# The first expert layer: VectorE and ScalarE exchange the order in which they write a chunk

### Which function is being tuned?

```python
gate_scores = softmax(x @ Wg + bg)
topk_scores, topk_idx = top_k(gate_scores, 2)
h  = relu(einsum("bnd,edf->ebnf", x, W1) + b1)     # E=8, D=128, F=512
eo = einsum("ebnf,efd->ebnd", h, W2) + b2
output = sum(topk_scores * take_along_axis(eo, topk_idx))
x = layernorm(x + output)
```

### What does the change do?

VectorE writes the full chunk straight from PSUM (adds the bias, takes the maximum with zero). ScalarE then writes the high part, also from PSUM, with the same function and its output rounded. A bank is free when both have read it. VectorE's own low parts come one chunk later in its order, and its copies of the last but one step's turned probabilities stand behind chunk 1 instead of ahead of chunk 0.

```diff
 # gpsimd
                     if not by_dve(n):
+                        pool.wait_ge(h_full_done, n + 1)
                         pool.wait_ge(h_high_done, n + 1)
                         low_part(nc.gpsimd, n).then_inc(low_by_pool, 1)
 # tensor, hidden(n)
                     if last_of_bank(n) is not None:
                         pe.wait_ge(h_full_done, last_of_bank(n) + 1)
+                        pe.wait_ge(h_high_done, last_of_bank(n) + 1)
 # vector
-                copy_turned(STEPS - 2, 0)
-                copy_turned(STEPS - 2, 1)
-
-                def high_part(n):
-                    dve.wait_ge(h_full_done, n + 1)
-                    if n >= HBUF:
-                        dve.wait_ge(h_used, n - HBUF + 1)
-                    nc.vector.tensor_copy(h_high[:, n % HBUF, :], h_full[:, n % FBUF, :]).then_inc(h_high_done, 1)
-                    if by_dve(n):
-                        dve.wait_ge(h_high_done, n + 1)
-                        low_part(nc.vector, n).then_inc(low_by_dve, 1)
+                def full_part(n):
+                    dve.wait_ge(h_done, n + 1)
+                    if n >= FBUF:
+                        wait_low(dve, n - FBUF)
+                    nc.vector.tensor_scalar(h_full[:, n % FBUF, :], ps[:, h_bank(n), 0:PTOK],
+                                            b1_sb[:, n % CHUNKS:n % CHUNKS + 1], 0.0, ALU.add,
+                                            ALU.max).then_inc(h_full_done, 1)
+                    if by_dve(n - 1):
+                        dve.wait_ge(h_high_done, n)
+                        low_part(nc.vector, n - 1).then_inc(low_by_dve, 1)
...
                     if n < ALL_CHUNKS:
-                        high_part(n)
+                        full_part(n)
+                    if n == 1:
+                        copy_turned(STEPS - 2, 0)
+                        copy_turned(STEPS - 2, 1)
                     if n == 1:
                         norm_heads(PARTS - 2)
 # scalar
                     if n < ALL_CHUNKS:
-                        act.wait_ge(h_done, n + 1)
-                        if n >= FBUF:
-                            wait_low(act, n - FBUF)
-                        nc.scalar.activation(h_full[:, n % FBUF, :], ps[:, h_bank(n), 0:PTOK], ACT.Relu,
-                                             bias=b1_sb[:, n % CHUNKS:n % CHUNKS + 1], scale=1.0).then_inc(h_full_done, 1)
+                        act.wait_ge(h_full_done, n + 1)
+                        if n >= HBUF:
+                            act.wait_ge(h_used, n - HBUF + 1)
+                        nc.scalar.activation(h_high[:, n % HBUF, :], ps[:, h_bank(n), 0:PTOK], ACT.Relu,
+                                             bias=b1_sb[:, n % CHUNKS:n % CHUNKS + 1], scale=1.0).then_inc(h_high_done, 1)
```

### What does the profiler show before the change?

How to read it: one execution, slowest core, us unless ns; L and a number is a source line. 1 busy time by engine, 2 the same in 40 slices (tenths; PEclk the granted TensorE clock), 3 DMA queues, 4 the chain that set the end, 5 groups by cost and what they waited for, 6 DMA issues and landing times.

```text
span 144.3 us, 5063 instructions; the slowest of 8 cores (143.1 to 144.3 us)
## 1 busy us (share of the span) xinstructions
PE 136.8 (95%) x2088; PEld 121.2 (84%) x2088; DVE 104.4 (72%) x242; ACT 99.0 (69%) x229; POOL 74.2 (51%) x81
## 2 busy tenths in 40 slices
PE   7999999999999999999999999999999999999940
PEld 7475768779878989989899898999989999999920
DVE  0087996578349483577936779886997999989952
ACT  4178975998548766487994586469749777796510
POOL 8100532356196939539063016666666677866730
PEclk9999999999999999999999999999999999999995
DMA  4997000022222530000000000000000000001001
GB/s 124 201 327 240 17 5 5 0 80 73 74 72 81 133 90 5 7 0 5 0 5 5 0 0 7 2 5 0 0 2 5 0 0 0 5 0 39 2 0 36
DMA packets 7335, 5.95 MB, mean 41 GB/s; under 512 B 656, under 2 KB 6032, under 8 KB 7312
## 3 DMA queue, kind: packets, MB, share of 16 engines
q1 hardware_dynamic: 7024, 5.23, 12.7%
q10 hardware_dynamic: 288, 0.39, 1.0%
HBM read 5.36 MB, written 0.26 MB: 39 GB/s over the span
## 4 chain that ended last, share of the span: by engine, by line
PE 84%; DVE 7%; issue 4%; ACT 2%; POOL 1%; DVEq 0%; ACTq 0%
PE ps L427 21%; PE ps L410 12%; PE ps L442 10%; PE ps L458 5%; PE ps L590 4%; PE ps L592 4%; PE ps L607 4%; PE ps L591 4%; PE ps L604 4%; PE ps L605 3%; DVE h_high L856 3%; PE ps L366 3%; PE ps L495 3%; PE ps L614 2%; DVE x_sb L868 2%
## 5 line engine op out<-in xcount | busy, mean ns | idle before, releaser
L300 POOL TENSOR_TENSOR h_low<-h_full,h_high 128x256 fp32r<-128x256 f32 x48 | 36.0, 769 | 22.6 <-DVE h_high L856 22.6
L1046 ACT ACTIVATE h_full<-ps,small 128x256 f32<-128x256 f32 x64 | 29.0, 477 | 12.1 <-PE ps L592 11.0
L974 ACT ACTIVATE probs<-ps,neg_max 128x256 f32<-128x256 f32 x64 | 25.1, 479 | 12.6 <-DVE neg_max L804 12.5
L427 PE MATMUL ps<-table,rel_rows 128*32 128x4 f32 (+60 forms) x1024 | 32.3, 275 | 0.3 <-issue 0.3
L427 PEld LDWEIGHTS ps<-table,rel_rows 128*32 128x32 f32 x1024 | 25.0, 110 | 6.3 <-issue 2.4
L804 DVE TENSOR_REDUCE neg_max<-ps 128x4 f32<-128x1024 f32 x15 | 18.4, 1224 | 11.9 <-PE ps L427 11.8
L856 DVE CAST h_high<-h_full 128x256 fp32r<-128x256 f32 x64 | 22.0, 369 | 3.5 <-ACT h_full L1046 3.3
L279 POOL TENSOR_TENSOR key_rows<-q_key,first_in 128x1024 fp32r<-128x1024 f32 x7 | 14.4, 2060 | 15.0 <-DVE q_key L662 15.0
L410 PE MATMUL ps<-keys,key_rows 128*128 128x256 f32 x128 | 19.5, 295 | 0.0
L590 PE MATMUL ps<-xh,w1h 128*128 128x256 f32 x64 | 19.3, 301 | 0.0
L410 PEld LDWEIGHTS ps<-keys,key_rows 128*128 128x128 f32 x128 | 16.3, 189 | 3.3 <-issue 2.9
(11 more groups left out here) (88 smaller groups left out, 232.5 us busy)
## 6 DMA issues: line engine op xcount, KB each, us to landing
raw<-W_dram SPq DMA_DIRECT2D x16, 256.0 KB, 6.2
table_sb<-table_in_dram SPq DMA_DIRECT2D x1, 320.5 KB, 6.3
wT_sb<-wT_dram ACTq DMA_DIRECT2D x1, 256.0 KB, 3.7
wtok_sb<-w_tok_dram SPq DMA_DIRECT2D x1, 256.0 KB, 7.8
out_dram<-out_sb SPq DMA_DIRECT2D x2, 128.0 KB, 1.8
first_in<-queries_in_dram SPq DMA_DIRECT2D x1, 152.0 KB, 3.5
later<-later_in_dram ACTq DMA_DIRECT2D x1, 128.0 KB, 6.5
small<-small_in_dram SPq DMA_DIRECT2D x1, 24.0 KB, 5.4
```

The source lines that it names most:

```text
L300: return engine.tensor_tensor(h_low[:, n % HBUF, :], h_full[:, n % FBUF, :], h_high[:, n % HBUF, :].bitcast(F32), ALU.subtract)
L427: last = nc.tensor.matmul(ps[g * STRIP:g * STRIP + n * SR, bank, cols.start + j0:cols.start + j1], lhs, table[:, sg, window:window + j1 - ...
L974: last = nc.scalar.activation(probs[:, s % 2, t, :], ps[:, bank, cols], ACT.Exp, bias=neg_max[:, s % 2, t:t + 1], scale=1.0)
L1046: nc.scalar.activation(h_full[:, n % FBUF, :], ps[:, h_bank(n), 0:PTOK], ACT.Relu, bias=b1_sb[:, n % CHUNKS:n % CHUNKS + 1], scale=1.0).th ...
```

### What were the times without the change?

| what | value |
|---|---|
| measured times | 164.38, 145.64, 164.30 us (median 164.3) |
| the profiled execution | 146.06 us, its span 144.3 us |
| granted TensorE clock, by core | 0.986 to 0.995 |
| PE (TensorE) busy | 136.8 us, 95% of the span |
| VectorE (DVE) busy | 104.4 us, 72% |
| ScalarE (ACT) busy | 99.0 us, 69% |
| GpSimd (POOL) busy | 74.2 us, 51% |
| chain that ended last | PE 84%, DVE 7%, issue 4%, ACT 2%, POOL 1% |
| ScalarE's full chunk from PSUM (L1046) | 64, 477 ns each; 12.1 us idle before, mostly waiting for PE |
| GpSimd's low part (L300) | 48, 769 ns each; 22.6 us idle before, waiting for VectorE |

### Did it help?

New time over old: 1.027, so slower.

The change takes 149.56 us (median) against 145.75 us in the same comparison: 1.027 times the time before, 95% interval 1.0239 to 1.0301, so 3.8 us slower. The profiled execution took 149.36 us. Medians, ratios and differences from here on leave out the executions in which some cores ran at a lower granted clock (164.30 and 164.38 us before, 165.25 us after with 0.817 on its two slow cores); with them the medians are 149.7 and 145.9 us. In the two profiles the granted clock of the cores is 0.991 to 0.999 after and 0.986 to 0.995 before.

The account below looks back on a forecast made before the run. TensorE was taken to bound the expert layers, with VectorE close behind. 146.06 us + 1.0 at the start + 0.3 of saturation + 1.8 for banks freed late in the first half = 149.2 us, range 146.8 to 152.5 us.

Parts of the forecast that it names:

- slower by over 2%: Whole kernel: the predicted sign, given a chance of 0.63, against 0.34 for within 2% and 0.03 for faster by over 2%.
- the price of VectorE's added work and of PSUM banks freed late: Expert layers: 0.3 us for saturation of VectorE and 1.8 us for banks freed late in the first half.
- TensorE is the bound, with at most 1 us to gain: Expert layers' two stretches: TensorE busy 24.39 and 25.00 of 25 us, so the change can take at most about 1 us.
- VectorE grows by 0.08 us per chunk, 4.8 us in 50, and becomes full: Expert layers: VectorE's chunk instruction goes from 344 to 420 ns, using up its 4.5 us idle; 0.3 us of saturation.
- A bank comes free after both reads: First-layer PSUM banks: VectorE 0.42 then ScalarE 0.48, about 1 us with handovers, plus VectorE's queue; 1.8 us late in first half.
- 1.0 us is lost at the start: Start of experts: rounded chunks 0 and 1 stand ahead of ScalarE's last exponentials, moving them from 84.05 to about 85.1 us.
- The strongest way to the other side: VectorE's PSUM read escapes GpSimd collisions, load hardly grows, start only partly paid: 147.0 us, within 2% (chance 0.34).

### Why the prediction came near in time and missed in its steps

The prediction was 149.2 us and slower by over 2%; measured were 149.6 us and 2.7%. The sign and the size held, but the sum is made of other terms than the ones that were forecast, and that they add up to nearly the same is luck. The step that failed is the price of VectorE's added work and of PSUM banks freed late (a bank is where TensorE writes a chunk, and it has to be read before the next one). Of the experts' 64 chunks the forecast charged late banks only in the first half, with 1.8 us, put nothing on them in the second half, and gave 0.3 us to a VectorE that would become as full as TensorE. Measured against the kernel before, TensorE fell behind by 0.47 us from chunk 12 to 32 and by 3.37 us from chunk 32 to 63, and VectorE did not become full.

**The main cause, as measured.** The kernel got slower by two things together. First, TensorE came to depend on VectorE's turn: a bank is now released 2.10 us after its last matmul instead of 0.70, because VectorE's queue, VectorE's read and ScalarE's read stand one after the other. With the bank held by both engines in the kernel before, no instruction added, it took 1.0135 times the time (the copies of turned probabilities that this edit also moved have a share in that). Second, VectorE has 3.46 us more work in the expert layers (53.80 to 57.26 us busy). More load on VectorE without the dependence, 5.16 us of memsets in the kernel before, took 1.0122 times the time. The change has both and takes 1.027.

That the two costs nearly add up does not settle their shares: the memsets are more load than the change adds, and behind chunk 12, where the start is over, TensorE falls 1.28 us behind with the held bank, 1.70 us with the memsets and 3.84 us with the change, so about 0.9 us of it belong to neither alone. The other way round, taking 5.15 us of low parts from VectorE within the change left 1.0080, so 1.9 of its 2.7% depend on how much stands in VectorE's queue, and 0.8% are lost even with less VectorE work than before.

How these would add up for any other load is not settled; closing single waits (a fifth bank for the chunks: 149.65 us; ScalarE rounding from SBUF and copying the expert's output one chunk earlier: 148.43 us) moved TensorE to the next result that was late.

**TensorE is the bound, with at most 1 us to gain: held as far as the runs go.** It was busy 49.38 of 50 us before and 47.14 after, and none of the nine variants was faster than the kernel before by more than its interval. What the change did to TensorE was to add waits: the same 510 matmuls took 60.68 us instead of 56.99.

**VectorE grows by 0.08 us per chunk, 4.8 us in 50, and becomes full: failed.** The instruction was sized at 420 ns and took 474. Counted as the forecast counted the old one, by busy time divided by 64, it went from 344 to 444 ns, so by 0.10 us. But VectorE's 16 low parts fell from 712 to 500 ns, 3.4 us in all, which was not foreseen, and in the same 50 us VectorE was busy 44.97 us after 45.52. The forecast then gave the load 0.3 us of cost. Taking the memsets' price (5.16 us of busy time cost 1.2%, about 1.8 us), an estimate for 3.46 us is 1.2 us; it takes cost and load as proportional, which no run shows. An average of 90% busy hides that the work comes in bursts: while the gates of the second half were computed, VectorE came 2.20 us late to chunk 39, and chunk 43 waited for its bank.

**A bank comes free after both reads, about 1 us plus VectorE's queue, and the queue sometimes reaches TensorE: the mechanism held.** Measured are 0.47 us for each of the reads and 1.15 us of waiting ahead of them. The place and the size were wrong: 1.8 us were forecast for the first half. By chunk 32, the end of that half, TensorE was 1.03 us behind, 0.56 of it from the start; at chunk 63 it was 4.40 us behind. The stalls of the second half fall where VectorE's queue holds the gates' work (chunks 33 to 45) and a normalisation, with a table load of 1.28 us on ScalarE between VectorE's write and ScalarE's read (56 to 61). The first half has such bursts as well, and two table loads; why they cost less there is only in part shown, by the 0.52 us given back at chunk 28.

**1.0 us is lost at the start: over-sized.** ScalarE's last exponentials of the attention did move, from 1.45 to 2.35 us after chunk 0's first matmul (82.60 to 84.05 before, 82.21 to 84.56 after), and TensorE was 0.95 us behind at chunk 8. But the kernel before lost time ahead of its last value products, so 0.56 us were left at chunk 12.

**What the sum left out.** Waits of the kernel before that later arrivals cover: 0.52 us at chunk 28, where TensorE had waited for the split tokens, and about 0.7 us behind the last chunk. The first is already in the 4.40 us of TensorE's delay at chunk 63; the second brings them down to 3.7 us. The spans of the two profiles (144.3 and 147.6) differ by 3.3 us only, as chunk 0 started 0.39 us earlier after the change; over the traces of the other runs that start lies between 82.0 and 82.8 us, so this is no gain of the change. The forecast came out near the time because the start and the first half were sized too large and these returns were missing on one side, and the second half's bursts were missing on the other.

**The strongest way to the other side, that the PSUM read escapes collisions with GpSimd and VectorE's load hardly grows: half of it happened.** The records did get steady (466 to 486 ns, against 273 to 848 for the cast), and the low parts shortened; the load still grew and the dependence cost time in any case.

### What carries over to other kernels?

Ask of an engine not only how busy it is, but how late it comes to its work and who waits for that. VectorE started on average 0.96 us after its input was ready before the change and 0.92 us after it. The first did little harm behind a buffer of six chunks; put in front of a PSUM bank, the same lateness cost. When an edit moves an engine from behind a deep buffer to ahead of a shallow one, count the bursts in its queue (gates, normalisations, table loads of the engine behind it), not its average, and expect that opening one wait shows the next as long as the engine itself is late.

### What did the runs show of the hardware that was not expected?

VectorE's rounding from SBUF took 289 ns in the median, from 273 up to 848; a plain copy of the same 128x256 from PSUM took 411 ns, and the write from PSUM with bias and maximum 466 to 486 ns. The Trainium skill, "VectorE: DVE Perf Modes", section "Mode 2×_2P — use both read ports for one tensor", says that this mode gives a one-source instruction two results per cycle and requires SBUF, PSUM having one read port for VectorE. The 273 ns against 411 agree with it in direction. What made some casts long was not isolated by a run.

VectorE's low parts fell from 838 to 524 ns in the median with the change, which takes the casts out of its queue; GpSimd's kept to 741 and 737 ns in the median, with the longest falling from 917 to 744. The Trainium skill, "SBUF — State Buffer", section "SBUF: two separate sides", says that a VectorE instruction with two SBUF inputs and a GpSimd instruction that reads SBUF lock each other out; the spread of VectorE's low parts, 414 to 762 ns after and 424 to 852 before, is what that would look like. Whether they meet less often after the change, and why, stays open; with the large memsets in the kernel before, its casts still there, the mean of VectorE's low parts fell as well, from 712 to 600 ns.

By the Trainium skill, "PSUM — Partial Sum Buffer", section "PSUM bank collisions raise a hardware error", two engines may not touch one bank in the same partitions at once, reads included; no run here shows it.

Memsets on VectorE added less busy time than their records last: in the kernel before, 64 of 85 ns (5.4 us) added 0.90 us and left the time at 0.9999, and 64 of 218 ns (14.0 us) added 5.16 us. With the larger ones VectorE's other records got shorter, the rounding from 369 to 339 ns on average.
